# Decoder layer on eight cores: the recurrent layer's order written out, equal weight for the context attention, and first passes on odd cores that no longer hold back

**Trace summary.** How to read it: one execution, slowest core, us unless ns; L and a number is a source line. 1 busy time by engine, 2 the same in 40 slices (tenths; PEclk the granted TensorE clock), 3 DMA queues, 4 the chain that set the end, 5 groups by cost and what they waited for, 6 DMA issues and landing times.

```text
span 628.9 us, 8460 instructions; the slowest of 8 cores (613.3 to 628.9 us)
## 1 busy us (share of the span) xinstructions
PE 565.5 (90%) x3233; PEld 387.4 (62%) x3233; DVE 392.6 (62%) x784; ACT 246.8 (39%) x466; POOL 138.0 (22%) x113
## 2 busy tenths in 40 slices
PE   7979899998969778799899888898897999999997
PEld 2768687686657424334445433233345999999996
DVE  5794575858875755768557492628135566666664
ACT  2531232132102356655601038362734454555431
POOL 0531131041131113201010000000001466565520
PEclk9989799999979987978999969889898999999999
DMA  6400200000042053120102601122000244544400
GB/s 216 116 8 1 58 2 1 1 1 0 2 117 43 1 142 94 50 77 1 50 2 68 158 0 30 41 66 71 2 1 17 81 132 146 146 147 147 134 26 30
DMA packets 33006, 38.11 MB, mean 61 GB/s; under 512 B 7665, under 2 KB 25660, under 8 KB 32956
## 3 DMA queue, kind: packets, MB, share of 16 engines
q1 hardware_dynamic: 32351, 37.46, 21.2%
q10 hardware_dynamic: 608, 0.04, 0.1%
HBM read 33.11 MB, written 4.38 MB: 60 GB/s over the span
## 4 chain that ended last, share of the span: by engine, by line
PE 53%; DVE 20%; ACT 4%; issue 2%; DMA 2%; POOL 1%; SPq 0%; DVEq 0%
PE late_PS L1752 10%; PE late_PS L1736 10%; DVE late_mx L2308 6%; PE late_PS L1644 6%; PE late_PS L1773 3%; PE late_PS L1622 3%; PE late_PS L1591 3%; PE late_PS L1325 2%; ACT late_pt L1930 2%; PE late_PS L1655 2%; PE late_PS L1490 2%; PE late_PS L1607 2%; DVE late_oT L2337 1%; PE late_PS L1768 1%; PE late_PS L1448 1%
## 5 line engine op out<-in xcount | busy, mean ns | idle before, releaser
L2602 POOL TENSOR_TENSOR late_w<-late_w_in,late_w 128x512 fp32r<-128x512 f32 x64 | 82.2, 1285 | 98.7 <-ACT late_w L1959 98.5
L2308 DVE TENSOR_REDUCE late_mx<-late_PS 128x2 f32<-128x308 f32 (+3 forms) x112 | 75.5, 733 | 39.4 <-PE late_PS L1595 26.3
L1930 ACT ACTIVATE late_pt<-late_PS 128x384 f32<-128x384 f32 (+3 forms) x192 | 81.4, 521 | 44.3 <-PE late_PS L1622 30.2
L1736 PE MATMUL late_PS<-late_h,late_w 128*128 128x384 f32 x384 | 79.2, 342 | 0.0
L1752 PE MATMUL late_PS<-late_mid,late_w 128*128 128x384 f32 x384 | 77.9, 338 | 0.6 <-DVE late_mid L2482 0.6
L1736 PEld LDWEIGHTS late_PS<-late_h,late_w 128*128 128x128 f32 x384 | 69.1, 192 | 0.6 <-issue 0.6
L1752 PEld LDWEIGHTS late_PS<-late_mid,late_w 128*128 128x128 f32 x384 | 68.0, 190 | 1.3 <-DVE late_mid L2482 0.8
L2480 DVE CAST late_mid<-late_PS 128x384 fp32r<-128x384 f32 x64 | 35.6, 557 | 45.2 <-ACT late_PS L1970 45.1
L1970 ACT ACTIVATE late_PS<-late_PS,late_eb 128x384 f32<-128x384 f32 x64 | 35.6, 556 | 67.9 <-PE late_PS L1736 67.9
L1591 PE MATMUL late_PS<-late_keys,late_qs 96*128 96x154 bf16 (+1 forms) x224 | 46.9, 321 | 12.4 <-DVE late_mx L2308 7.6
L1622 PE MATMUL late_PS<-late_qs,late_keys 99*128 99x384 bf16 (+3 forms) x192 | 52.0, 358 | 6.6 <-ACT late_pt L1930 4.6
(11 more groups left out here) (255 smaller groups left out, 872.4 us busy)
## 6 DMA issues: line engine op xcount, KB each, us to landing
late_w_in<-in_L_ffn_e_w SPq DMA_DIRECT2D x64, 256.0 KB, 3.4
late_xq_store<-late_parts SPq DMA_DIRECT2D x4, 384.0 KB, 2.8
late_qs<-late_xq_store SPq DMA_DIRECT2D x8, 192.0 KB, 3.6
late_k_store<-late_parts SPq DMA_DIRECT2D x4, 384.0 KB, 2.5
late_keys<-late_k_store SPq DMA_DIRECT2D x8, 192.0 KB, 3.5
late_shares<-late_w_store SPq DMA_DIRECT2D x8, 192.0 KB, 3.7
late_w_mamba<-in_L_attn_in_proj_w SPq DMA_DIRECT2D x2, 512.0 KB, 7.6
late_w_mamba<-in_L_attn_A_proj_w SPq DMA_DIRECT2D x1, 1024.0 KB, 8.2
```

The lines of the kernel that those rows point to most:

```text
L1736: m = nc.tensor.matmul(banks(use)[:, i * w:(i + 1) * w], w1[:, load % 2, k, a, f * P:(f + 1) * P], h2[:, k, bb, c0:c0 + w], start=(k == 0 ...
L1930: nc.scalar.activation(pt[0:ksz, index % PTS, j0 % 2:j0 % 2 + per, a:w], banks(use)[0:ksz, 0:per * w].rearrange("p (j k) -> p j k", j=per) ...
L2308: nc.vector.tensor_reduce(mx[:, unit(s, n) % 2, t, j0:j0 + per], src, AX.X, ALU.max).then_inc(evicted["dve"], 1)
L2602: nc.gpsimd.tensor_tensor(piece_to(load, i, 1), piece_from(load, i), piece_to(load, i, 0).bitcast(F32), ALU.subtract).then_inc(lo_made, 1)
```

**Old kernel.**

| What | Value |
|---|---|
| time, median of 3 | 631.96 us (630.18 to 633.18) |
| profiled execution: its time, its span on the slowest core | 632.84 us, 628.9 us |
| spans of the odd cores 1, 3, 5, 7 | 628.0, 627.2, 627.9, 628.9 us |
| spans of the even cores 0, 2, 4, 6 | 613.8, 613.3, 616.0, 618.5 us |
| busy on core 7: PE, DVE, ACT, POOL | 565.5, 392.6, 246.8, 138.0 us |

**Task.**

```python
# recurrent layer, on xn = rmsnorm(layernorm(x))
x_in, z = split(xn @ in_proj_w);  x_in = silu(x_in)
a_mod = sigmoid(x_in @ A_proj_w + A_proj_b);  a_base = sigmoid(A_base)
B_in, C_in = x_in @ B_proj_w, x_in @ C_proj_w
h_t = a_mod_t * a_base * h_(t-1) + B_t x_t;  y_t = C_t . h_t
x = x + layernorm(x) + ((y + D * x_in) * silu(z)) @ out_proj_w
# context attention, 16 heads of 16, 154 keys
x = x + softmax(q k^T / 4) v @ Wo + bo
# block: causal self attention, then top 2 of 8 experts (256 -> 1024 -> 256, gelu)
x = x + block(layernorm(x))
```

**Change tried.** The three woven tracks of the recurrent layer are replaced by one written order. While a quarter is scanned, the two later ones are prepared at fixed places between its steps: `m_A`, `m_bc`, `m_z`, `m_rep` and the four decay stages of the next quarter, and `m_turn` and `m_in` of the one after it. The recurrent layer and the context track are woven with equal weights. On odd cores, whose share owns no tiles of the first half, a first pass takes banks although rows of maxima are due. The busy products also wait for the tables, which are made near the start.

```diff
--- before.py
+++ after.py
@@ -115,15 +115,11 @@
 MIX = 2
-A_FIRST = 1
-BC_FIRST = 0
 STREAMS = ("read", "join", "rows", "end", "first", "second", "mixture")
 POOL_PARTS = ((CROSS, 0, 0), (CROSS, 1, 0), (SELF, 1, 0))
-MAMBA_FIRST, SCAN_FIRST, LATE_FIRST = 8, 6, 2
+MAMBA_FIRST = 1
 PAIRS = ("m_in", "m_z", "m_A", "m_rep", "m_zT", "m_U", "m_J")
@@ -378,9 +374,9 @@
         self.pt_base, self.pts, self.pv_end, self.pvs = {}, 0, {}, 0
         self.firsts, self.late = {}, None
         self.rows_ready, self.pv_ready, self.stored, self.fetched = {}, {}, {}, {}
-        self.done = {of: 0 for of in ("first", "rows", "keys", "second", "raw", "end", "mixture", "early", "prepared", "routed")}
+        self.done = {of: 0 for of in ("first", "rows", "keys", "second", "raw", "end", "mixture", "routed")}
         self.h2_ready = {}
-        self.tables, self.channels = NEVER, {}
+        self.tables, self.channels, self.decayed, self.turned = NEVER, {}, 0.0, 0.0
         self.pe_end, self.spare, self.warm = 0.0, False, False
@@ -457,119 +453,121 @@
-    def early(self, q):
-        if q == 1:
-            self.work("dve", WORK_US["m_norm"], "m_norm", 1)
-        done = self.work("dve", WORK_US["m_xs"], "m_xs", q)
-        self.clock.run("dve", 0.75)
-        if q == 0:
-            self.work("dve", WORK_US["tables"], "tables")
-            self.clock.run("pool", 1.1, self.work("dve", 2.6, "m_stats", 1))
-        yield 1, done
+    def turn_in(self, q):
         done = yield from self.through("act", "m_turn", q)
         if q > 0:
             self.work("pool", WORK_US["m_x_parts"], "m_x_parts", q, after=self.clock.run("act", 0.6))
-        yield 1, done
-        done = yield from self.through("act", "m_in", q)
-        if q == 0:
-            for name, act, pool in zip(WEIGHT_PARTS, (1.0, 1.9, 0.3), (2.3, 4.5, 0.5)):
-                self.clock.run("pool", pool, self.work("act", act, "w_parts", name))
-        else:
-            yield 0.0, lambda: 0.0 if q < 2 or ("m_bc", q - 1) in self.uses else NEVER
+        self.turned = done
+        yield 1, 0.0
+    def take_in(self, q):
+        done = yield from self.through("act", "m_in", q, after=self.turned)
+        if q > 0:
             done = self.work("pool", WORK_US["xin_parts"], "xin_parts", q, after=self.clock.run("act", 1.0))
         self.channels[q] = done
-        yield 4, 0.0
-        if q >= A_FIRST:
-            yield from self.through("act", "m_z", q)
-            self.clock.run("act", TABLE)
...
         yield 2, 0.0
-    def scan(self, q):
-        yield 0.0, lambda: 0.0 if self.done["prepared"] > q else NEVER
-        spread = yield from self.through("dve", "m_rep", q)
+    def gate(self, q):
+        yield from self.through("act", "m_z", q)
+        self.clock.run("act", TABLE)
         yield 1, 0.0
-        turned = yield from self.through("act", "m_zT", q)
-        yield 1, spread
-        yield from self.through("dve", "m_G", q)
-        yield 3, turned
...
+    def tokens(self, q):
+        self.work("dve", WORK_US["m_xs"], "m_xs", q)
+        self.clock.run("dve", 0.75)
+    def decay(self, q, stage):
+        self.decayed = self.work("dve", WORK_US["m_decay"], "m_decay", q, stage, after=self.decayed)
     def mamba(self):
-        def earlies():
-            for q in range(1, self.share.quarters):
-                yield 0.0, lambda: 0.0 if ("m_A", q - 1) in self.uses and (
-                    q < 2 or ("m_y", q - 2, KI // KP - 1) in self.uses) else NEVER
...
         done = self.work("dve", 1.3, "m_stats", 0, after=LANDED)
         yield 2, self.clock.run("pool", 1.7, done)
         done = self.work("dve", WORK_US["m_norm"], "m_norm", 0)
         yield 3, done
-        yield from self.early(0)
+        self.tokens(0)
+        self.work("dve", WORK_US["tables"], "tables")
+        self.clock.run("pool", 1.1, self.work("dve", 2.6, "m_stats", 1))
+        yield from self.turn_in(0)
+        yield from self.take_in(0)
+        for name, act, pool in zip(WEIGHT_PARTS, (1.0, 1.9, 0.3), (2.3, 4.5, 0.5)):
+            self.clock.run("pool", pool, self.work("act", act, "w_parts", name))
+        self.decayed = yield from self.through("act", "m_A", 0, after=self.channels[0])
+        self.work("dve", WORK_US["m_norm"], "m_norm", 1)
+        self.tokens(1)
+        self.tables = self.clock.run("dve", 0.8, self.work("pe", 0.3, "tabU"))
+        self.warm = self.spare = True
+        yield 0.3, 0.0
+        self.decay(0, 0)
+        yield from self.gate(0)
+        yield from self.turn_in(1)
+        self.decay(0, 1)
+        yield from self.take_in(1)
+        yield from self.through("act", "m_bc", 0)
+        self.decay(0, 2)
+        yield from self.gate(1)
+        spread = yield from self.through("dve", "m_rep", 0)
+        self.decay(0, 3)
+        done = yield from self.through("act", "m_A", 1, after=self.channels[1])
+        for q in range(self.share.quarters):
+            spread, done = yield from self.quarter(q, spread, done)
+    def quarter(self, q, spread, channels):
+        here, ahead, P1 = q + 1 < self.share.quarters, q + 2 < self.share.quarters, KI // KP - 1
+        yield 0.0, self.decayed
+        turned = yield from self.through("act", "m_zT", q)
+        yield 1, spread
+        yield from self.through("dve", "m_G", q)
+        yield 1, turned
+        weights = self.work("pool", WORK_US["m_W"], "m_W", q, 0)
+        done = yield from self.through("dve", "m_U", q, 0)
+        first = self.work("dve", WORK_US["m_scan"], "m_scan", q, 0, after=max(done, weights))
+        first = self.work("act", WORK_US["m_H"], "m_H", q, 0, after=first)
+        weights = self.work("pool", WORK_US["m_W"], "m_W", q, 1)
+        done = yield from self.through("dve", "m_U", q, 1)
+        second = self.work("dve", WORK_US["m_scan"], "m_scan", q, 1, after=max(done, weights))
+        self.work("dve", 1.2, "m_fold", q)
+        if here and q > 0:
+            channels = yield from self.through("act", "m_A", q + 1, after=self.channels[q + 1])
+        turned = yield from self.through("act", "m_J", q, 0, after=first)
+        second = self.work("act", WORK_US["m_H"], "m_H", q, 1, after=second)
+        if here:
+            yield from self.through("act", "m_bc", q + 1)
+            self.decayed = channels
+            self.decay(q + 1, 0)
+        yield 1, turned
+        yield from self.through("dve", "m_y", q, 0)
+        if ahead:
+            self.tokens(q + 2)
+        turned = yield from self.through("act", "m_J", q, 1, after=second)
+        if here and q > 0:
+            yield from self.gate(q + 1)
+        if here:
+            self.decay(q + 1, 1)
+        if ahead:
+            yield from self.turn_in(q + 2)
+        yield 1, turned
+        done = yield from self.through("dve", "m_y", q, 1)
+        if here:
+            self.decay(q + 1, 2)
+        if ahead:
+            yield from self.take_in(q + 2)
+        if here:
+            spread = yield from self.through("dve", "m_rep", q + 1)
+            self.decay(q + 1, 3)
+        yield 1, done
+        yield from self.through("dve", "m_out", q, after=done)
+        return spread, channels
     def groups(self, s, n):
@@ -584,7 +582,7 @@
         for t, j0, per, keys in self.groups(s, n):
             at = ("first", s, n, t, j0, per, keys)
             size = 1 if keys <= BANK else 2
-            yield 0.0, lambda: NEVER if self.rows_due() else self.room(size)
+            yield 0.0, lambda: NEVER if self.share.own[0] and self.rows_due() else self.room(size)
             self.add(*at)
             self.fill(size, per * (keys / 2400 + 0.06 * (s == SELF)), *at)
             self.firsts.setdefault((s, n), []).append(at)
@@ -1764,6 +1762,7 @@
             def busy(count, key):
                 if key is None:
+                    pe.wait_ge(table_made, 3)
                     for _ in range(count):
                         nc.tensor.matmul(PS[:, 7, :], ident_bf[:], ident_bf[:, 0:1].to_broadcast([P, BANK]),
                                          start=True, stop=True)
```

More of the change, by code:

```diff
@@ L479, in early @@
+        yield 1, 0.0
+    def take_in(self, q):
+        done = yield from self.through("act", "m_in", q, after=self.turned)
+        if q > 0:
             done = self.work("pool", WORK_US["xin_parts"], "xin_parts", q, after=self.clock.run("act", 1.0))
         self.channels[q] = done
-        yield 4, 0.0
-        if q >= A_FIRST:
-            yield from self.through("act", "m_z", q)
-            self.clock.run("act", TABLE)
-            done = 0.0
-        self.done["early"] = q + 1
-        yield 4, done
@@ L490, in latter @@
[L490 to L511, removed]
@@ L545, in mamba @@
-    def mamba(self):
-        def earlies():
-            for q in range(1, self.share.quarters):
-                yield 0.0, lambda: 0.0 if ("m_A", q - 1) in self.uses and (
-                    q < 2 or ("m_y", q - 2, KI // KP - 1) in self.uses) else NEVER
[L551 to L564, removed]
@@ L567, in mamba_head @@
-    def mamba_head(self):
```

(3 more changed lines are left out.)

**Estimate beforehand.** The prediction took an odd core to set the end, its first third bound by the recurrent layer's chains between engines. Gains of 12 and 4.8 us, 17 us, less about 3 us, left 14 us: 632 - 14 = 618 us, range 606 to 630.

**Effect.** The kernel now needs 3.4% less time.

| | before | after |
|---|---|---|
| time, median | 632.57 us (630.18 to 634.53) | 611.14 us (609.40 to 612.26) |
| profiled execution: spans of the odd cores 1, 3, 5, 7 | 628.0, 627.2, 627.9, 628.9 us | 603.3, 606.5, 602.9, 605.8 us |
| profiled execution: spans of the even cores 0, 2, 4, 6 | 613.8, 613.3, 616.0, 618.5 us | 604.6, 603.7, 605.7, 604.6 us |

The ratio is 0.966, with a 95% interval of 0.9618 to 0.9703: faster by 21.4 us. The odd cores lost 20.7 to 25.0 us and the even ones 9.2 to 13.9 us, so that both kinds now end together.

The account below looks back on a forecast made before the run.

Parts of the forecast that it names:

- An odd core sets the end, and its recurrent layer bounds the first third: Whole kernel: core 7 ends last, 628.9 us against 618.5 on the slowest even core; the recurrent layer bounds its first third.
- Four microseconds from each of three quarters, and 4.8 us for the wait of the last: 17 us: Recurrent layer: 12 us less over three quarters, mostly filler, plus the last quarter's 4.8 us wait for spread rows.
- Three microseconds taken back for equal weight and for first passes without a hold: About 3 us lost: context work delays the recurrent chain, and odd-core first passes hold banks that rows of maxima want.
- The even cores gain some 8 us and stay below the odd ones: Even cores, with three quarters, should gain some 8 us of their own and stay below the odd cores.
- The strongest way to the other side: Context splits and maxima on VectorE lengthen every quarter by 2 us: about 638 us; slower by over 0.5%, chance 0.11.

**Why the prediction came out right, with one step wrong in sign and one not carried to the even cores.**

**The main cause, as measured.** The time fell from 632.6 to 611.1 us (ratio 0.966) because two things were gained. The written order shortens the recurrent layer's quarters on the odd cores: with the order but the recurrent layer still woven 8 to 1, the kernel took 621.9 us (ratio 0.9821), and the last output product of core 7 came at 187.9 us, 15 us sooner than before. The smaller share of the recurrent layer, against the context attention that it is woven with, lets the context attention into its waits: with the old order at weight 5.4, which by the costs that the steps report is the share of the changed kernel, it took 623.9 us (ratio 0.9814), and on core 5 the last output product stayed at 202.6 us while the first product with rows of maxima, the place that the attention has reached, came at 185.0 us, after 214.9 us before on the same core. The product of the two ratios is 0.9638, next to the 0.966 of both. That sum holds on the odd cores, whose spans fell in the mean by 11.7 us with the order alone, by 12.6 us with the share alone and by some 22 us with both. On the even cores it does not: the order alone made them 1.0 us longer, the share alone 4.2 us shorter, and both together some 10 us shorter; why they need both is not shown. (In both kernels, as in the changed one, a first pass on an odd core no longer holds back while rows of maxima are due. The old order at weight 8 without that hold was not run, so that its part in the 623.9 us stays open.)

**An odd core sets the end, and its recurrent layer bounds the first third.** Right. The odd cores gave back 20.7 to 25.0 us, on core 7 with 13.7 us of it at the end of the recurrent layer. What it did not reckon with is how near the even cores are: all eight now end within 3.6 us, so a further gain on one kind alone moves the time little.

**Four microseconds from each of three quarters, and 4.8 us for the wait of the last: 17 us.** Right in kind, and close in sum. The quarters of core 7 became shorter by 2.4, 6.0 and 10.7 us, together 19.1 us. In the first two, 10.0 us of filler went while they became 8.4 us shorter, as forecast. In the last, filler stayed (9.0 and 8.8 us): the 4.80 us wait for the spread rows is gone, and the sixteen products behind it take 3.6 us at full clock where they took 6.3 us in a stretch with a granted clock of 0.56, which the prediction did not count. What was missed is the head: the first quarter came 5.4 us later, since the norm of the second part went ahead of the tables on VectorE and there waited for GpSimd. With that put back, the first quarter's product came 3.7 us sooner, and the odd cores took 7.7 us less in the mean. As a gain of the whole, 17 us was too much: with the order but weight 8, core 7 was 15.5 us shorter, but the time fell by only some 11 us (ratio 0.9821), as the even cores gained nothing and one of them was mostly the last.

**Three microseconds taken back for equal weight and for first passes without a hold.** This step failed, and in its sign. The weight was read as a cost to the recurrent chain with nothing on the other side, although the prediction itself had said that the attention can fill the waits. Going from weight 8 to 1 beside the written order took the time from 621.9 to 611.1 us, 10.8 us less, and delayed the last output product of core 7 by only 1.4 us. The hold is worth nothing beside the written order: with it put back the kernel took 609.9 us. With that term alone put right the sum would have come to 604 us. The 618 us forecast came within 7 us of the 611.1 us measured in part by luck, since the 17 us for the order, some 11 us as measured, err the other way.

**The even cores gain some 8 us and stay below the odd ones.** Their gain was 9.2 to 13.9 us, but not from the recurrent layer, as forecast: its last output product on core 4 came at 159.7 us after 156.4 us before. With the order and weight 8 the even cores took 613.8 to 619.1 us, as before. Their gain came only when the weight was added to the order. And they no longer stay below: the two kinds meet.

**The strongest way to the other side: at equal weight every quarter is 2 us longer, 638 us.** It came at another share. With the old tracks at weight 1 the kernel took 640.1 us, and with the written order at the same share 646.1 us, where the last quarter of core 7 took 52.7 us against 28.4 us. Maxima on VectorE, the mechanism named, are a part of it: they took 13.1 us of a last quarter of 62.3 us with the old tracks at weight 1 and no hold, against 0.5 us of 39.0 us before. The rest of that stretch was not traced. In the changed kernel it did not come, because the written steps report costs of 9 a quarter to the planner where the old ones reported 49, so that "equal weight" was only a step from a share of 8 to one of 5.4. The prediction took the number in the change at its word; it could have added up the costs in the code beside it.

**What to carry to other kernels.**

A weight in a scheduler means nothing without the costs that it divides: when a change rewrites the steps, add up what they report before comparing weights, and compare two schedules at one share. A chain bound by latency has two separate remedies, a tighter order of its own steps and other work in its waits. Here they nearly added up on the odd cores, while the even ones gained much only from both together; too much of the second starves the chain (646 us at a share of 1 in either order, without the hold). Where different cores end close together, look at each kind, since the part gained on one kind alone is soon cut off by the other.

**What the runs showed of the hardware that was not expected.**

A small instruction on VectorE can wait for a whole one on GpSimd. In the changed kernel two tensor scalars of 128x256 took 4.21 us, and ended at 27.87 us, 0.58 us after GpSimd had ended its own of 3.81 us at 27.29 us; the same two took 0.73 us once they were moved away from it. Just before, one of only 128x6 took 1.96 us beside a GpSimd instruction of 2.00 us, and ended 0.03 us after it. By the Trainium skill, page "SBUF — State Buffer", section "Who interferes with whom", a VectorE instruction in a two-port mode and one of GpSimd take a shared pair of ports whole, and the later one is blocked until the earlier ends. The trace agrees, with the 4.21 us against 0.73 us.

In one profiled run, the old tracks at weight 5.4, cores 6 and 7 were granted a clock of 0.81, neither full nor half, from 80 to 165 us, and there their sixteen output products took 4.38 us, against 3.70 us on core 5 at 1.00. Here are the stretches of core 7, and the first of them on core 5 (the columns: stretch, its length, busy us and instructions of PE, PEld, DVE, ACT and POOL, then PEclk, DMA share and GB/s).

```profile
80.00:120.00 40.00, 40.00 (x220) 32.40 (x220) 24.02 (x43) 11.26 (x16) 8.64 (x6) 0.81 0.00 1
120.00:165.00 45.00, 44.78 (x232) 34.42 (x229) 29.27 (x61) 11.14 (x17) 12.71 (x11) 0.81 0.00 1
```
```profile
80.00:120.00 40.00, 38.52 (x246) 30.89 (x245) 26.30 (x50) 11.26 (x16) 7.91 (x6) 1.00 0.00 1
```

On core 7 of that run the last output product came at 214.29 us, 11.7 us after that of core 5, but its span was only 7.3 us longer (619.9 against 612.6 us). The price of the old tracks at that share hardly rests on it: in two other executions of the same kernel no core's mean clock was below 0.934, and they took 621.9 and 624.2 us. The Trainium skill, page "TensorE: Matmul & The Clock Gate", section "Seeing it yourself", describes a third state at 13/16 of the clock, 0.81, into which a limiter takes a whole die. The value agrees. The extent does not, and here the trace decides: cores 4 and 5 of the same die were granted 1.00 from 80 to 120 us.
